# Weight casts moved ahead of the loops that use them, with a split projection loop

**Profiler page.** How to read it: one execution, slowest core, us unless ns; L and a number is a source line. 1 busy time by engine, 2 the same in 40 slices (tenths; PEclk the granted TensorE clock), 3 DMA queues, 4 the chain that set the end, 5 groups by cost and what they waited for, 6 DMA issues and landing times.

```text
span 8011.5 us, 45435 instructions; the slowest of 8 cores (7928.5 to 8011.5 us)
## 1 busy us (share of the span) xinstructions
PE 2925.4 (37%) x11136; PEld 1115.3 (14%) x11136; DVE 3912.6 (49%) x5725; ACT 1957.9 (24%) x2902; POOL 345.6 (4%) x652
## 2 busy tenths in 40 slices
PE   6200011000200011000546777777766637556352
PEld 3000000000000000000212222222222212223121
DVE  6189954999189954998132222222223343321404
ACT  4133312322132312332223333333320000021212
POOL 0100010000100010000000000000000000100010
PEclk9655566555655556555777777777767767778676
DMA  3500044000700044000301111111112222322231
GB/s 66 42 10 0 0 42 49 0 0 0 83 8 0 0 43 48 0 0 5 81 11 25 19 19 21 21 18 21 21 28 44 50 48 42 59 55 42 74 63 49
DMA packets 126942, 242.20 MB, mean 30 GB/s; under 512 B 19096, under 2 KB 39576, under 8 KB 126428
## 3 DMA queue, kind: packets, MB, share of 16 engines
q0 software_dynamic: 85792, 148.81, 15.7%
q1 hardware_dynamic: 40892, 90.49, 3.7%
HBM read 339.04 MB, written 29.96 MB: 46 GB/s over the span
## 4 chain that ended last, share of the span: by engine, by line
DVE 34%; PE 30%; issue 11%; DMA 8%; ACT 8%; another core or an unknown queue 6%; SPq 1%; DVEq 1%; POOL 1%; ACTq 0%; POOLq 0%
DVE h_band L712 16%; PE psF L1284 6%; PE psF L1501 6%; PE psF L1311 5%; ACT attT L1323 4%; DVE h_band L724 4%; PE psF L1701 3%; PE psF L1713 3%; PE psF L1298 2%; DVE h_band L733 2%; PE psF L898 2%; DVE xc_a L1553 2%; DMA xc_a<-gvo_f 1%; DMA wzD<-winp_z 1%
## 5 line engine op out<-in xcount | busy, mean ns | idle before, releaser
L712 DVE TENSOR_TENSOR_SCAN h_band<-daD,hcol,dxD 128x512 f16<-128x512 f32 x1024 | 1303.2, 1278 | 2.3
L623 ACT ACTIVATE daD<-dtD,c_A 128x512 f32<-128x512 f32 x1024 | 732.3, 721 | 1828.9 <-DVE h_band L712 1818.7
L590 PE MATMUL psA<-woD,xc_a 128*128 128x512 bf16 x256 | 70.8, 401 | 2759.9 <-DVE xc_a L762 2728.0
L1323 ACT ACTIVATE attT<-psF 128x1024 bf16<-128x1024 f32 x512 | 498.4, 1022 | 631.2 <-PE psF L1298 625.9
L1372 DVE TENSOR_TENSOR ost<-psF,rlbG 64x512 bf16<-64x512 f32 x64 | 42.4, 680 | 1132.4 <-DMA rlbG<-lrow 534.2
L1284 PE MATMUL psF<-wvG,act_a 128*128 128x512 bf16 x2048 | 491.5, 395 | 173.5 <-DVE ost L1372 145.7
L1501 PE MATMUL psF<-xc_a 128*128 128x512 bf16 x2048 | 476.9, 398 | 30.9 <-DVE xc_a L1553 30.9
L1298 PE MATMUL psF<-qT_aug,kT_aug 65*128 65x512 bf16 x1024 | 384.1, 481 | 207.1 <-ACT attT L1323 204.5
L707 DVE TENSOR_TENSOR dxD<-uD,bb_sb 128x512 bf16<-128x512 bf16 x960 | 408.0, 425 | 95.7 <-DVE h_band L712 2.8
L1311 PE MATMUL psF<-attT,v_aug 128*65 128x512 bf16 x1024 | 381.3, 554 | 88.2 <-ACT attT L1323 88.2
L590 PEld LDWEIGHTS psA<-woD,xc_a 128*128 128x128 bf16 x256 | 22.3, 100 | 2805.4 <-issue 2789.8
(11 more groups left out here) (212 smaller groups left out, 3819.9 us busy)
## 6 DMA issues: line engine op xcount, KB each, us to landing
xc_a<-wo POOLq DMA_DIRECT2D x128, 256.0 KB, 8.8
xc_a<-w POOLq DMA_DIRECT2D x128, 256.0 KB, 12.4
wzD<-winp_z POOLq DMA_DIRECT2D x64, 256.0 KB, 3.9
woD<-woutT POOLq DMA_DIRECT2D x64, 256.0 KB, 4.8
wvG<-wv POOLq DMA_DIRECT2D x32, 512.0 KB, 6.7
xreD<-xin SPq DMA_DIRECT2D x16, 512.0 KB, 26.9
bb_sb<-xp_d POOLq DMA_DIRECT2D x64, 128.0 KB, 53.6
cb_sb<-xp_d POOLq DMA_DIRECT2D x64, 128.0 KB, 57.6
```

Of the source, the lines that this page charges most:

```text
L623: inc(s.activation(daD[n % 2][:], dt[:], AF.Exp, scale=c_A[:, dc * NN + n: dc * NN + n + 1]), "da")
L712: last = v.tensor_tensor_scan(h_band[:, n * TW:(n + 1) * TW], daD[n % 2][:], dxD[n % 2][:], hcol[:, dc * NN + n: dc * NN + n + 1], op0=OP. ...
L1323: inc(s.activation(attT[:, (2 * grp) * 512:(2 * grp + 2) * 512], psF1[:, slot:slot + 1024], AF.Exp, scale=0.125), "gs")
```

**Timings so far.**

- time, median of 2 runs: 8057.8 us (8046.94 to 8068.65)
- profiled execution: 8013.1 us
- its span, slowest core: 8011.5 us (cores 7928.5 to 8011.5)
- granted TensorE clock, mean: 0.658
- PE busy: 2925.4 us (37%)
- DVE busy: 3912.6 us (49%)
- ACT busy: 1957.9 us (24%)
- POOL busy: 345.6 us (4%)
- HBM read, written: 339.04 MB, 29.96 MB
- software queue: 148.81 MB, 15.7% of 16 engines' span

**Computes.**

```
x = x + ln(mamba(ln(x)))                    # 2048 x 1024, inner 2048, 16 states
src = ln(x)
q, k = rope(src Wq), rope(src Wk)           # 16 heads of 64
gv, go = top2 of 8 experts of sigmoid(src Wsel)
v = sum_e gv_e (src Wv_e)                   # per head
o = softmax(q k^T / 8) v
src2 = sum_h sum_e go_he (o_h Wo_he)        # Wo: 64 tiles of 128 x 1024
s = ln(src + src2)
out = x + ln(ln(s + relu(s W1 + b1) W2 + b2))   # W1, W2: 32 tiles of 128 x 1024 each
```

**Modification.** Three internal HBM tensors hold bfloat16 copies of `w1`, `w2` and `wo`. Three large HBM-to-HBM transfers on the GpSimd queue fill them, behind the gate weights and ahead of the first `wvG` load. The output projection and the feed-forward part load from the copies; the `w2` tiles are issued by ScalarE in place of GpSimd. The `src` loads before the transposes go from SyncE to GpSimd. The q/k projection releases its PSUM banks two by two.

```diff
+    d_w1b = nc.dram_tensor("w1b", [32, 128, 1024], BF16, kind="Internal").ap()
+    d_w2b = nc.dram_tensor("w2b", [32, 128, 1024], BF16, kind="Internal").ap()
+    d_wob = nc.dram_tensor("wob", [64, 128, 1024], BF16, kind="Internal").ap()
...
-    @block.sync
-    def _(sync):
+    @block.gpsimd
+    def _(gp):
...
-            dma(sync, f"eq{st % 4}", srcre[(st // 2) % 2][:, (st % 2) * D:(st % 2 + 1) * D],
+            dma(gp, f"eq{st % 4}", srcre[(st // 2) % 2][:, (st % 2) * D:(st % 2 + 1) * D],
                 d_srcsp[st * 128:(st + 1) * 128, :])
...
-            if m >= 1:
-                wge(t, "s", F_S0 + m)
-            for n in range(4):
-                ps = psF1[:, n * 512:(n + 1) * 512]
...
-            inc(last, "t")
+            for half in range(2):
+                hm = 2 * m + half
+                if hm >= 2:
+                    wge(t, "s", F_S0 + hm - 1)
+                for n in range(2):
+                    nn = half * 2 + n
+                    ps = psF1[:, (half * 2 + n) * 512:(half * 2 + n + 1) * 512]
...
+                inc(last, "t")
...
+    @block.gpsimd
+    def _(gp):
+        dma(gp, "pc", d_w1b, d_w1)
+        dma(gp, "pc", d_w2b, d_w2)
+        dma(gp, "pc", d_wob, d_wo)
+    PC_ALL = cnt["pc"]
...
+        wge(gp, "pc", PC_ALL)
         for sh in range(2):
             for u in range(64):
...
-                                     wosl(u % 8)[:, :], d_wo[u])
+                                     wosl(u % 8)[:, :], d_wob[u])
...
-                    dma(gp, "hw0", w1sl(m)[:, :], d_w1[r * 8 + m])
-                for m in range(8):
-                    dma(gp, "hw1", w2sl(m)[:, :], d_w2[r * 8 + m])
+                    dma(gp, "hw0", w1sl(m)[:, :], d_w1b[r * 8 + m])
...
     @block.scalar
     def _(s):
+        wge(s, "pc", PC_ALL)
         for sh in range(2):
             for r in range(4):
+                ri = sh * 4 + r
+                if ri == 0:
+                    wge(s, "og", ogSt(1, 7, 7))
+                else:
+                    wge(s, "ht", htW2(*( (ri - 1) // 4, (ri - 1) % 4, 1, 3)))
+                for m in range(8):
+                    dma(s, "hw1", w2sl(m)[:, :], d_w2b[r * 8 + m])
```

More of the change, by code:

```diff
@@ L816, in _build @@
         return nc, tap_handles
-    mksem("mh", "os0", "os1", "eq", "eqr", "eq0", "eq1", "eq2", "eq3", "fw0", "fw1", "hq", "oq0", "oq1", "po0", "po1", "ow0", "ow1",
+    mksem("pc", "mh", "os0", "os1", "eq", "eqr", "eq0", "eq1", "eq2", "eq3", "fw0", "fw1", "hq", "oq0", "oq1", "po0", "po1", "ow0", "ow1",
           "hw0", "hw1", "hq2", "outq0", "outq1", "asp")
@@ L835, in _build @@
     E_T0, E_S0 = cnt["t"], cnt["s"]
-    @block.sync
-    def _(sync):
-        wge(sync, "ot", 64)
-        wge(sync, "epv", 6 * 16)
-        wge(sync, "ssr", cnt["ssr"])
+    @block.gpsimd
+    def _(gp):
+        wge(gp, "ot", 64)
+        wge(gp, "epv", 6 * 16)
+        wge(gp, "ssr", cnt["ssr"])
         for st in range(16):
             if st >= 4:
-                wge(sync, "s", E_S0 + st - 3)
-            dma(sync, f"eq{st % 4}", srcre[(st // 2) % 2][:, (st % 2) * D:(st % 2 + 1) * D],
+                wge(gp, "s", E_S0 + st - 3)
+            dma(gp, f"eq{st % 4}", srcre[(st // 2) % 2][:, (st % 2) * D:(st % 2 + 1) * D],
                 d_srcsp[st * 128:(st + 1) * 128, :])
@@ L884, in _ @@
             if m >= 2:
-                wge(gp, "t", F_T0 + m - 1)
+                wge(gp, "t", F_T0 + 2 * (m - 1))
             QG_QK[m] = dma(gp, "fw0" if m % 2 == 0 else "fw1", wqkF[m % 2][:], d_wqk[m])
@@ L892, in _ @@
             wge(t, "fw0" if m % 2 == 0 else "fw1", QG_QK[m])
-            if m >= 1:
-                wge(t, "s", F_S0 + m)
-            for n in range(4):
-                ps = psF1[:, n * 512:(n + 1) * 512]
[L897 to L900, removed]
-            inc(last, "t")
+            for half in range(2):
[5 more added lines that the diff above has]
+                    ps = psF1[:, (half * 2 + n) * 512:(half * 2 + n + 1) * 512]
+                    for k in range(8):
+                        last = t.matmul(ps, wqkF[m % 2][:, k * 128:(k + 1) * 128],
+                                        srcT(k)[:, nn * 512:(nn + 1) * 512],
+                                        start=(k == 0), stop=(k == 7))
+                inc(last, "t")
     @block.scalar
@@ L905, in _ @@
         for m in range(16):
[L906 to L910, removed]
+            for half in range(2):
+                hm = 2 * m + half
+                wge(s, "t", F_T0 + hm + 1)
+                for n in range(2):
+                    nn = half * 2 + n
+                    ps = psF1[:, (half * 2 + n) * 512:(half * 2 + n + 1) * 512]
+                    last = s.copy(role(m)[:, nn * 512:(nn + 1) * 512], ps)
+                inc(last, "s")
     F_QK_EVAC = cnt["s"]
@@ L965, in _ @@
     def _(gp):
-        wge(gp, "t", F_T0 + 16)
+        wge(gp, "t", F_T0 + 32)
         dma(gp, "qcx", wqkF[0][:], d_wsel[0])
```

**Estimate beforehand.** The prediction took the copies to hold up the first head beyond 157 us of hiding work; 103 us exposed cancelled 103 us gained from shorter waits elsewhere, giving 8055 us, range 7970 to 8180.

**Outcome.** Run time went up by 0.65%.

The time is 8097.55 us (median of 43 runs), against 8035.75 us before (median of 42 runs). The ratio is 1.0065, with a 95% interval from 1.0043 to 1.0086. The change made the kernel slower by about 0.65%, some 52 us (35 to 69 us by the interval).

What follows compares the result with a forecast made beforehand.

Steps and rivals of the forecast that it cites:

- 103 us of gain: Whole kernel: 78 us feed-forward, less 15 fifth round, plus 35 q/k projection, plus 15 output projection, less 10 src loads.
- 103 us of exposed copy: Before the first head: copies put at 260 us, of which 157 us of rope, gates and norms hide a part.
- The rest holds up the first head: Between gate weights and first wvG load: 157 us of work hide the copies; what remains, 103 us, delays head 0.
- The copies at 260 us: GpSimd queue, before the first wvG load: 218 us for reading 128 tiles, raised to 260 for HBM writing and eight cores.
- Half the wait in the feed-forward rounds: Feed-forward weight loads: bfloat16 halves the bytes and the 27.3 us wait, 13 us less in six rounds, about 78 us.
- The fifth round: Feed-forward: no gain; ScalarE issues w2 loads only behind the first half's epilogue, adding some 15 us to a 106.6 us wait.
- 35 us from the split of the projection: q/k projection: the split removes TensorE's 35.6 us of waiting for ScalarE, counted as 35 us of gain.
- 15 us in the output projection: Output projection: small gate transfers, waited for 238.0 us, share the engines with the wo bursts; 15 us of gain.
- 10 us for the src loads moved to GpSimd: Transposes of src: its loads, waited for 49.6 us, may cost 10 us more when issued from GpSimd.
- The strongest way to slower: Copies: casting at half the loads' rate takes 436 us, exposes 279, time about 8234 us; slower by over 2% had 0.13.

**Why the prediction was wrong.**

The main cause of the slowdown is where the three copies stand. They keep all 16 DMA engines 97% busy for some 298 us, and TensorE's next operand from HBM is needed after 113 us. That operand landed only when the copies were through, and the gate stretch (from TensorE's first gate product to its first norm product) grew from 112.8 to 298.0 us, by 185 us. With the same copies issued during the scan, the kernel took 7909.37 us against 8043.17 us before (ratio 0.982, interval 0.977 to 0.987). With the copies alone added to the old kernel the ratio was 1.029 (1.022 to 1.036). The other stages gain about 123 us together, so that 62 us are lost on balance in the profiles; the ratio of 1.0065 gives 52 us (35 to 69).

The prediction was 8055 us, no change, from 103 us of gain against 103 us of exposed copy. The measured 8097.55 us lies in its range of 7970 to 8180 us, but the two sides don't cancel, and the loss is clear of the noise. Nor is the forecast near for a good reason alone: the exposed copy was 82 us too low, and 20 us of that were offset by luck, as the gain was too low as well. Step by step:

- **"The rest holds up the first head", after 157 us that hide the copies. Wrong, and the step that failed.** It counted the hiding time up to the first value-weight load, since that load follows the copies on GpSimd's queue. But six constants of 4 KB for the norms are issued on SyncE's queue 107 us after the first gate product, and before the change TensorE used them at 113 us. They use the same 16 engines as the copies. The last one landed 188 us after its issue, at the end of the copies, against 1.7 us before. So the hiding time was 113 us, not 157 us: 44 us.
- **The copies at 260 us. Too low.** They took 298 us: another 38 us. The two errors make 82 us, which is 185 less 103. The prediction had priced what is read (128 tiles at 27.3 / 16 us, 218 us) and added a guess for the rest. In bytes, 67.1 MB were read and 33.6 MB written in 298 us, 338 GB/s for both; the float32 loads had read 8.4 MB in 27.3 us, 307 GB/s. Priced by reading and writing together, 100.7 MB at 307 GB/s give 328 us, nearer to the mark than 218. That the written bytes cost as much as the read ones was not isolated. The Trainium skill, in DMA: Bandwidth & Descriptors, section Specifications, gives an HBM limit of about 358 GB/s for each core, a stack's 716 GB/s divided by its two cores; the 338 GB/s measured here for both directions stay below it.
- **Half the wait in the feed-forward rounds. Right.** Six rounds had waited 26.7 us each (27.3 us was the mean with the fifth) and now waited 14.4 us. The fifth round was forecast to lose 15 us, since ScalarE issues its loads only behind the epilogue of the first half. It went from 106.6 + 31.0 = 137.6 us to 148.9 us, 11 us more. A first-round wait of 14 us was missed. Before, these loads had landed some 75 us ahead of their use; now ScalarE issues the `w2` loads behind its copies of the transposes, when TensorE is already waiting (on core 6 from 7133.6 us on; TensorE had ended the transposes at 7133.3 us and began the round at 7148.8 us). The feed-forward part gained 57 us and lost 6.5 us ahead of it; the forecast was 63.
- **35 us from the split of the projection. Right in kind, too small.** The stage gained 52 us in the medians over the cores. The 35.6 us of waiting for ScalarE went to nothing. Besides, TensorE's products took 113.05 us where they had taken 131.53 us, at a granted clock of 0.96 instead of 0.88 (the slowest core of each profile). That is 18 us more.
- **15 us in the output projection. Too small:** 28.6 us.
- **10 us for the src loads moved to GpSimd. Too large:** the stage of the transposes is 1.5 us longer.
- **The strongest way to slower** had the right place and another reason: a cast at half the rate of the loads, 436 us. The copies were not that slow. The loss came from a nearer reader.

How small loads come to wait so long was settled too. While both queues had work, they moved packet for packet: 407 of the copy and 407 of the constants in 120 us, at 32.8 KB and 4.7 us for one of the copy. The constants bring 9 packets for each load and engine, and the first four loads landed 42 to 43 us apart; the last two landed with the end of the copies. With the six constants joined into one load of 128 rows in place of 768, it landed in 45 us, in the middle of the copies. With the copies cut into 128 transfers, whose packets averaged 8.2 KB and 1.15 us in that stretch, the six landed 11 us apart, in 74 us. So a small row waits for one large packet on its engine, and what counts is the number of rows times the time of such a packet. The Trainium skill says in DMA: Bandwidth & Descriptors, section Queues, rings and completion order, that an engine goes round its queues and changes only between packets. By that rule both results are what one would expect, and the traces agree: 407 packets against 407. Neither cure was enough alone, because head 0's weights stood behind the copies on the same queue. It started 314 and 319 us after the first copy's issue, against 353 us. The times were 1.004 (0.999 to 1.008) and 1.000 (0.995 to 1.005) of the kernel before.

**What to carry to other kernels.**

In this kernel a bulk transfer held up a small one on another queue, and not only those on its own. So look on all queues for the first transfer of any size that an engine waits for behind the bulk one, and count the hiding time up to there. Price a copy within HBM by bytes read and bytes written: here that came nearer than the bytes read alone, though their costs were not told apart. If the kernel has a long stretch bound by one compute engine with idle DMA engines, as the scan here, put it there: the same copies that lost 185 us cost nothing visible in the scan. Where a small transfer must run beside a bulk one, give it few rows.

**What was not expected of the hardware.**

- One transfer of 24 KB in 128 rows of 192 bytes took 45 us beside the copies, and six transfers of 4 KB in 768 rows of 32 bytes took 188 us, and would have taken longer had the copies not ended. The first of the six, with 128 rows and 4 KB, took 44.5 us. The number of rows counted, not the bytes.
- One HBM-to-HBM transfer of 16 MB moved in packets of 32.8 KB; in 128 transfers of 256 KB they averaged 8.2 KB. Both took about the same time in all (head 0, which waited for their end, started 314 and 319 us after the first issue).
- TensorE's granted clock in the projection was 0.88 with short pauses between tiles and 0.96 to 0.98 without them on six of eight cores, so more of the stretch ran at the higher of its two levels, 2.4 GHz. In other profiles pairs of cores had 0.79 to 0.85 in the same stretch, with 134 to 145 us. What sets this was not tried.
- With the copies moved into the scan, one profile had the heads at 1735 to 1787 us at a granted clock of 0.68 to 0.73, and a second of the same kernel 1713 to 1720 us at 0.75 to 0.76. A single profile does not carry a difference of some tens of us in that stage.
